# Reordered seams of a fused attention and mixture-of-experts kernel, and an end on centred expert weights

## The chip, the cores and the metric

The kernel runs on one core of one Trainium2 chip. The metric is the device time of one execution in microseconds. Before the change it is 480.32 us, the median of 3 runs (479.0 to 481.94).

## What is computed

The reference takes x (4 sequences of 1024 tokens, width 128) and a conditioning vector for each sequence. Only the parts that matter here are shown; every matrix is small (128 wide), there are 16 heads of 8 channels, and 8 experts with hidden width 512, of which each token uses 2.

```python
mod = (_silu(L0_c) @ L0_wmod).reshape(L0_c.shape[0], 6, 1, -1)
sa, ca, ga, sb, cb, gb = (mod[:, 0], mod[:, 1], mod[:, 2], mod[:, 3], mod[:, 4], mod[:, 5])
ga = (2 * (ga >= 0) - 1) * jnp.maximum(jnp.abs(ga), 0.25)
gb = (2 * (gb >= 0) - 1) * jnp.maximum(jnp.abs(gb), 0.25)
h = _layernorm(x, axis=-1) * (1 + ca) + sa
x = x + ga * _L0_attn_ref(h, ...)        # gated linear attention: q, k, v, decays, per-head key norms
h = _layernorm(x, axis=-1) * (1 + cb) + sb
x = x + gb * _L0_ffn_ref(h, ...)
...
# in _L0_ffn_ref: softmax over 8 logits, top 2, weights divided by their sum + EPS_GATE
for e in range(num_experts):
    h = jax.nn.gelu(xf @ W1[e] + b1[e], approximate=False)
    y = h @ W2[e] + b2[e]
    out = out + cw[:, e:e + 1] * y
mu = out.mean(axis=-1, keepdims=True)
var = out.var(axis=-1, keepdims=True)
out = (out - mu) / jnp.sqrt(var + EPS_LN) * gamma + beta
```

The last normalisation has no memory of a row's mean, and a common factor of its two expert outputs changes it only through EPS_LN.

## The kernel before

Five engines run programs written out by hand: PE (matrix products), DVE and ACT (elementwise), POOL (elementwise, and the indirect DMAs), SP (the other DMAs). Each takes its own instructions strictly in the order of the code; they meet only through named semaphores (`wait_ge`). A step n (0 to 7, `NT` = 8) is 128 tokens of each of the 4 sequences: one tile of 128 partitions by 512 columns.

**Projections.** DVE computes row statistics (`row_statistics`, L904), POOL the inverse deviations (`inverse_deviations`, L1359, a power of four columns), DVE normalises (`normalize`, L916, the line of the trace is L922), PE transposes (L614), DVE modulates (L931), PE multiplies (`projections`, L617: decays L622, q L625, k L627, keys and values by token L632), and ACT evacuates the five results (`a_step`, L367). POOL squares the keys (`squares`, L1353), DVE sums them, and POOL raises the sums of the first step to the power -0.5 (`first_inverse_norms`, L1365, line L1369), four times 16 columns. DVE runs one step ahead with the normalisation, so a late inverse deviation stops DVE, and through it PE. Between the transposes of step 1 and the projections of step 0, PE does the modulation products (L651 to L654), which need the second half of the weights. ACT's last `a_step(7)` stands behind `spread_values(0)`, `keep_decays(0)` and `spread_decay(0)` (L504 to L508).

**Attention steps.** The recurrence is computed by chunks of 32 tokens. DVE turns gates into decay matrices by a scan (`decay_rows`, L1018, 512 columns) and weighs PE's scores by them (`weigh`, L1033). PE then multiplies by the values (`weighted_values`, L703) and adds what comes from the carried state (`state_terms`, `take_state_terms`, L1038). The step 0 is written out by hand (DVE L1163 to L1204); at its end DVE does the reciprocal of the key norms of all other steps (L1191, 448 columns), the clamp of the second gain (`clamp_gain`), the router weights and their centring (L1195, L1196), and then the state terms of step 0, behind a wait for the decays that ACT keeps (`keep_decays(1)`, L388). `dve_step` for steps 1 to 7 follows; it begins with `add_values` (L1047). Beside it POOL scatters the tokens of the step before to their experts' places in DRAM (`send_rows`, L1402, 8 indirect DMAs a step).

**Experts.** After the last step DVE counts rows for each expert and writes the table of 72 row blocks (L1234 to L1255); SP waits for all scatters and loads blocks of 128 rows (`load_rows`, L326). A block is transposed (PE L845, DVE L1275), multiplied by W1 (PE L853), biased (DVE L1280), put through the gelu (ACT L556), multiplied by W2 (PE L860), biased with b2 (DVE L1285), and scattered by POOL to the token's pair of rows in `y_rows` (L1471). ACT copies the expert's W1, b1 and b2 for each block from the table `wtab` (L551). W2 lies in `w2s`, 4096 columns.

**The end.** SP waits until every pair is stored and loads the pairs, step by step, 4 DMAs of 128 KB each (L346). For a step ACT scales the first of the two outputs by its share (`share`, L575), DVE adds the second by its share (`sum_rows`, L1312) and takes mean and variance (L1058, L1063), ACT takes the root (L581), DVE the reciprocal and the mean product (L1328, L1330), ACT applies both (`scale_sums`, L588), DVE multiplies by gamma and the gain (L1337) and adds to x (L1339), and SP stores (L351). The parts are staggered: in iteration n, DVE does the sum of step n, the factors of n-1 and the residual of n-2.

## Time and profile before

| | |
|---|---|
| median of the runs | 480.32 us |
| the profiled execution, its own time | 478.27 us |
| its span, first to last instruction | 476.4 us |
| PE, DVE, ACT, POOL busy | 66%, 73%, 51%, 48% of the span |
| mean granted clock of PE | 0.804 |

The span goes by four parts: projections until about 60 us, attention steps until about 236 us, routing until 256.5 us, the experts until 430 us, and the end. Busy time is a share of each engine's own span; what decides is which engine or transfer the others wait for in each part. A row of the timeline gives the start and the length in us, the engine, the line, the instruction with its shapes (x4 are four alike), and in brackets how long the engine was idle before and what released it. The line numbers are those of the kernel before.

### The profile page before, as it was taken

The page shows a single profiled execution, that of the slowest core. Times are in us where ns is not written, and L with a number is a line of the kernel's source. Part 1 is how long each engine was busy: PE and PEld are TensorE (multiplying, and loading weights), DVE is VectorE, ACT ScalarE, POOL GpSimd, SP SyncE. Part 2 cuts the span into 40 slices and gives each one's busy share as a digit, 9 for nine tenths or more (in the row PEclk, how much of TensorE's full clock was granted, in tenths as well). Part 3 has the DMA queues.
Part 4 walks back from the last instruction along what each step waited for, and adds up shares of the span by engine and source line. Part 5 has one row for each costly group of instructions (what it writes and reads, how often), then busy time and mean ns, then how long its engine had stood idle before and what let it go on. Part 6 is the DMA issues. An engine that isn't in the chain of part 4 may idle for free.

```text
span 476.4 us, 16319 instructions
## 1 busy us (share of the span) xinstructions
PE 315.8 (66%) x5548; PEld 257.1 (54%) x5549; DVE 346.5 (73%) x1153; ACT 244.7 (51%) x479; POOL 229.8 (48%) x218
## 2 busy tenths in 40 slices
PE   1797788387666786676404978887889999890000
PEld 1554444265445555454304878787888888880000
DVE  5588569799999999996641756666666666662996
ACT  1173486246746546543304555655565655652873
POOL 2056820116878878786770454565544444441000
PEclk9997998666776655757555999999999999996555
DMA  8901600204234642911121121121212212115933
GB/s 207 166 1 23 165 2 14 78 14 104 57 101 125 209 114 78 291 31 38 47 76 36 46 61 50 51 55 48 61 46 59 58 48 61 53 38 134 219 89 88
DMA packets 42755, 38.62 MB, mean 81 GB/s; under 512 B 10045, under 2 KB 36160, under 8 KB 42704
## 3 DMA queue, kind: packets, MB, share of 16 engines
q1 hardware_dynamic: 35184, 27.51, 23.6%
q0 software_dynamic: 4352, 8.47, 5.6%
q10 hardware_dynamic: 3168, 1.94, 1.5%
q8 instruction: 35, 0.57, 0.5%
q14 instruction: 16, 0.13, 0.1%
HBM read 25.75 MB, written 12.67 MB: 81 GB/s over the span
## 4 chain that ended last, share of the span: by engine, by line
DMA 14%; PE 14%; DVE 13%; issue 11%; POOL 3%; ACTq 2%; SPq 1%; ACT 1%; DVEq 1%; POOLq 0%
DMA work<-sorted_rows 13%; PE ps L853 9%; DVE work L1270 2%; PE ps L845 2%; DVE work L1312 2%; POOL sorted_rows L1402 2%; DVE work L1058 2%; DVE work L1268 2%; PE ps L712 1%; PE ps4x L860 1%; ACTq L536 1%; PE ps4x L724 1%; DVE work L1337 1%; DVE work L1280 1%; DVE work L1063 1%
## 5 line engine op out<-in xcount | busy, mean ns | idle before, releaser
L1471 POOL DMA_INDIRECT y_rows<-work x72 | 70.9, 985 | 98.9 <-DVE work L1285 93.7
L1402 POOL DMA_INDIRECT sorted_rows<-h2x,pos x64 | 71.2, 1112 | 26.1 <-issue 16.8
L853 PE MATMUL ps<-work,gz 128*128 128x128 f32 x576 | 80.9, 284 | 0.1
L860 PE MATMUL ps4x<-kv,work 128*128 x576 | 77.8, 278 | 0.9 <-ACT work L556 0.9
L1280 DVE TENSOR_TENSOR work<-ps,gz 128x512 f32<-128x512 f32 x72 | 49.6, 689 | 39.1 <-PE ps L853 39.1
L556 ACT ACTIVATE work<-work 128x512 f32<-128x512 f32 x72 | 45.4, 630 | 60.4 <-DVE work L1280 37.8
L853 PEld LDWEIGHTS ps<-work,gz 128*128 128x128 f32 x576 | 71.5, 195 | 2.5 <-issue 0.3
L860 PEld LDWEIGHTS ps4x<-kv,work 128*128 128x128 f32 x576 | 70.6, 193 | 1.3 <-issue 1.3
L551 ACT ACTIVATE gz<-qk 128x644 f32 x72 | 53.2, 740 | 16.0 <-issue 13.9
L1018 DVE TENSOR_TENSOR_SCAN work<-work,diag 128x512 f32<-128x512 f32 x32 | 45.3, 1421 | 0.0
L845 PE MATMUL ps<-ct,work 128*128 128x128 f32 x72 | 22.0, 306 | 34.7 <-DMA work<-sorted_rows 34.7
L1275 DVE COPY work<-ps 128x128 f32<-128x128 f32 x72 | 20.5, 285 | 31.1 <-PE ps L845 30.8
L845 PEld LDWEIGHTS ps<-ct,work 128*128 128x128 f32 x72 | 10.3, 143 | 41.6 <-issue 32.0
L712 PE MATMUL ps<-work 128*32 128x32 f32 x1024 | 17.2, 237 | 14.7 <-issue 9.1
L421 ACT ACTIVATE work<-work,ct 128x512 f32<-128x512 f32 x32 | 20.5, 710 | 9.2 <-DVE mod L1193 8.0
L712 PEld LDWEIGHTS ps<-work 128*32 128x32 f32 x1024 | 15.3, 149 | 16.2 <-issue 9.9
L1285 DVE TENSOR_TENSOR work<-ps4x,gz 128x128 f32<-128x128 f32 x72 | 20.5, 285 | 1.9 <-PE ps4x L860 1.9
L1033 DVE TENSOR_TENSOR work<-work,ps4x 128x512 f32<-128x512 f32 x32 | 21.3, 667 | 0.1
L408 ACT ACTIVATE work<-qk,ct 128x512 f32<-128x512 f32 x32 | 21.4, 723 | 0.0
L439 ACT ACTIVATE work<-ps,ct 128x128 f32<-128x128 f32 x32 | 10.2, 482 | 20.8 <-PE ps L683 20.8
L461 ACT ACTIVATE work<-xs,work 128x128 f32<-128x128 f32 x32 | 13.2, 482 | 14.2 <-issue 9.7
L1357 POOL TENSOR_TENSOR work<-kv 128x512 f32<-128x512 f32 x8 | 8.4, 1046 | 25.1 <-ACT kv L376 25.1
(200 smaller groups left out, 655.8 us busy)
## 6 DMA issues: line engine op xcount, KB each, us to landing
work<-a_rows SPq DMA_DIRECT2D x64, 128.0 KB
work<-sorted_rows SPq DMA_DIRECT2D x72, 65.0 KB, 1.8
qk<-y_rows SPq DMA_DIRECT2D x32, 128.0 KB, 4.1
qk<-in_w SPq DMA_DIRECT2D x1, 2048.0 KB
out_x<-xs SPq DMA_DIRECT2D x32, 64.0 KB, 1.8
y_rows<-work POOLq DMA_INDIRECT x72, 2.3
xs<-in_x SPq DMA_DIRECT2D x4, 256.0 KB, 8.1
sorted_rows<-h2x,pos POOLq DMA_INDIRECT x64
```

The source lines that it names most:

```text
L408: last = nc.scalar.activation(Qx[m][:, h * W:(h + 1) * W], step_view(qT, n), ACT.Copy, scale=CA["head_of"][:, h:h + 1])
L551: nc.scalar.activation(w1e[m], wtab[:, bass.ds(e * EW, EW)], ACT.Copy).then_inc(S("w1e_ready"), 1)
L556: nc.scalar.activation(ge[m], h1[m], ACT.Gelu).then_inc(S("gelu_ready"), 1)
L712: last = nc.tensor.matmul(dst, ab[n % 2 * B + b][:, h * C:(h + 1) * C], v[:, :, (h % HG) * HD:(h % HG + 1) * HD], start=True, stop=True)
L845: nc.tensor.transpose(ps[m][:, 0:P], xg[m4][:, 0:P], ident).then_inc(S("Tx_done"), 1)
L853: last = nc.tensor.matmul(ps[2 + m][:, c * P:(c + 1) * P], w1e[m4][:, c * P:(c + 1) * P], xTe[m], start=True, stop=True)
L860: last = nc.tensor.matmul(ps[4 + m][:, 0:P], ge[m][:, c * P:(c + 1) * P], w2s[:, bass.ds(e * F + c * P, P)], start=(c == 0), stop=(c == FC ...
L1018: nc.vector.tensor_tensor_scan(ab[t % 8], ab[t % 8], diag[:, :], 0.0, ALU.mult, ALU.add).then_inc(S("E_ready"), 1)
L1033: nc.vector.tensor_tensor(e, e, rowbank[:, :, 0:P], ALU.mult).then_inc(S("P_ready"), 1)
L1280: V.tensor_tensor(h1[m].rearrange("p (c t) -> p c t", c=FC), ps[2 + m][:, :].rearrange("p (c t) -> p c t", c=FC), w1e[m4][:, F:F + FC].uns ...
L1402: nc.gpsimd.indirect_dma_start(sorted_rows, bass.IndirectOffsetOnAxis(ap=pos[q % 2][:, k * B + b:k * B + b + 1], axis=0), h2x[q % 2][:, b, ...
L1471: nc.gpsimd.indirect_dma_start(y_rows, bass.IndirectOffsetOnAxis(ap=idy[m].bitcast(I32), axis=0), ye[m], None, bounds_check=bound, oob_is_ ...
```

## The change

It has six parts.

- PE does the projections of step 0 ahead of the transposes of step 1 and of the modulation products.
- POOL does each inverse deviation ahead of the power of the key norms, and `decayed_keys(0, 0)` ahead of the squares of steps 6 and 7.
- ACT does `a_step(7)` ahead of `keep_decays(0)`, `decay_gates(1)` and `spread_decay(0)`, and `keep_decays(1)` ahead of `spread_values(1)`. PE's `weighted_values(0)` waits for the first centring only.
- DVE takes the state terms of step 0 ahead of the reciprocal and the clamp, and the wait for the kept decays moves behind them and behind a decay scan.
- DVE subtracts from every row of W2 and from b2 its mean, between routing and experts: two reductions and two multiply-adds, over 8 x 128 and 32 x 128 columns. So an expert output has mean zero by itself.
- At the end DVE forms y1 + r y2, with r the ratio of the two gate weights, ACT squares and sums it (`accum_out`, written to PSUM), DVE adds the mean square to EPS_LN times the squared sum of the gate's terms, ACT takes the root, and DVE multiplies by the reciprocal and by gamma in one instruction and adds to x. The pairs are loaded in groups of 1, 1, 2 and 4 steps, half of each group by SP and half by ACT, and the last step is stored by both.

```diff
+        y_v = y_rows.rearrange("(b m i k) d -> b i m (k d)", b=B, i=C, k=2)
+        out_v = out.rearrange("b (n c i) d -> n b i c d", c=NC, i=C)
+        Y_GROUPS = ((0, 1), (1, 2), (2, 4), (4, NT))
+        def load_pairs(eng, half):
+            for m in range(4):
+                eng.wait_ge(S(f"y_stored{m}"), 16 * (NB // 4))
+            for g, (lo, hi) in enumerate(Y_GROUPS):
+                wait(eng, S(f"rows_in{g}"), 16 * (NB // 4))
+                for b in range(2 * half, 2 * half + 2):
+                    eng.dma_start(qk_flat[b * C:(b + 1) * C, lo * 2 * W:hi * 2 * W].rearrange("p (m w) -> p m w", w=2 * P),
+                                  y_v[b, :, lo * NC:hi * NC]).then_inc(S(f"rows_in{g}"), 16)
+        def store_out(eng, half, first, last):
+            for n in range(first, last):
+                eng.wait_ge(S("x3_ready"), n + 1)
+                for b in range(2 * half, 2 * half + 2):
+                    eng.dma_start(out_v[n, b], rows_of(xs[:, n], b)).then_inc(S("out_stored"), 16)
...
-            for m in range(4):
-                sp.wait_ge(S(f"y_stored{m}"), 16 * (NB // 4))
...
-            for n in range(NT):
...
-                for b in range(B):
-                    sp.dma_start(rows_of(qk_flat[:, n * 2 * W:(n + 1) * 2 * W], b), y_v[n, b]).then_inc(S(f"rows_in{m}"), 16)
-            out_v = out.rearrange("b (n c i) d -> n b i c d", c=NC, i=C)
-            for n in range(NT):
-                sp.wait_ge(S("x3_ready"), n + 1)
-                for b in range(B):
-                    sp.dma_start(out_v[n, b], rows_of(xs[:, n], b)).then_inc(S("out_stored"), 16)
+            load_pairs(sp, 0)
+            for n in range(NT - 1):
+                store_out(sp, 0, n, n + 1)
+                store_out(sp, 1, n, n + 1)
+            store_out(sp, 0, NT - 1, NT)
...
             spread_values(0)
+            a_step(NT - 1)
             keep_decays(0, ps[6:8])
+            decay_gates(1)
             act.wait_ge(S("slots_zeroed"), 2)
             spread_decay(0)
-            a_step(NT - 1)
-            decay_gates(1)
...
             spread_decay(1)
+            keep_decays(1, (ps[0], ps[2]))
             spread_values(1)
-            keep_decays(1, (ps[0], ps[2]))
...
+            act.wait_ge(S("centred"), 1)
...
-            def deviation(n, m):
...
+            def squares(n):
+                act.wait_ge(S("pair_ready"), n + 1)
+                wait(act, S("square_ready"), n - 1)
+                for b in range(B):
+                    u = n * B + b
+                    last = nc.scalar.activation(ps[4 * (n % 2) + b][:, 0:P], ysum[n % 4][:, b * P:(b + 1) * P], ACT.Square, accum_out=squares_of[:, u:u + 1])
+                last.then_inc(S("square_ready"), 1)
+            def deviation(n):
                 act.wait_ge(S("varC"), n + 1)
...
-            def scale_sums(n, m):
...
-                for b in range(B):
-                    last = nc.scalar.activation(ysum[m][:, b * P:(b + 1) * P], ysum[m][:, b * P:(b + 1) * P], ACT.Identity,
...
-                last.then_inc(S("scaledC"), 1)
+                wait(act, S("rstdC"), n - 3)
+                nc.scalar.activation(stdC[n % 4], squares_of[:, n * B:(n + 1) * B], ACT.Sqrt).then_inc(S("stdC"), 1)
+            load_pairs(act, 1)
             for n in range(NT):
-                share(n, n // 4, n % 4)
-                if n >= 1: deviation(n - 1, (n - 1) % 4)
-                if n >= 2: scale_sums(n - 2, (n - 2) % 4)
-            deviation(NT - 1, 3)
-            scale_sums(NT - 2, 2)
-            scale_sums(NT - 1, 3)
+                squares(n)
+                if n >= 1: deviation(n - 1)
+            deviation(NT - 1)
+            store_out(act, 1, NT - 1, NT)
...
             transposes(0)
+            projections(0)
             transposes(1)
...
             last.then_inc(S("mod_done"), 1)
-            projections(0)
             for n in range(2, NT):
...
+            pe.wait_ge(S("wc_ready"), 1)
+            weighted_values(0)
             pe.wait_ge(S("wc_ready"), 2)
-            weighted_values(0)
...
+                if isinstance(i, int):
+                    pe.wait_ge(S("centred"), 2)
...
             decay_rows(1, 1)
-            dve.wait_ge(S("kn_ready"), 1)
-            nc.vector.reciprocal(rest, rest).then_inc(S("rk_ready"), 1)
-            clamp_gain(1, mod, mod[:, 2])
-            nc.vector.tensor_scalar(mod[:, 1], mod[:, 1], 1.0, None, ALU.add).then_inc(S("mod_ready"), 1)
             dve.wait_ge(S("centre_done"), 2)
             nc.vector.scalar_tensor_tensor(out=wgc[:, :], in0=ps[2][:, 0:B * E], scalar=-1.0 / P, in1=wgc[:, :], op0=ALU.mult, op1=ALU.add)
             nc.vector.tensor_tensor(lgc[:, :], ps[2][:, B * E:(B + 1) * E], bgs[:, :], ALU.add).then_inc(S("wc_ready"), 1)
...
             nc.vector.tensor_scalar(basebf[:, :], CA["expert_base"], 1.0 / P, None, ALU.mult)
             nc.vector.tensor_copy(onesb[:, :], CA["ones"]).then_inc(S("bf_ready"), 1)
             dve.wait_ge(S("a_stored"), 16 * NC * 2)
+            take_state_terms(0)
+            dve.wait_ge(S("kn_ready"), 1)
+            nc.vector.reciprocal(rest, rest).then_inc(S("rk_ready"), 1)
+            clamp_gain(1, mod, mod[:, 2])
+            nc.vector.tensor_scalar(mod[:, 1], mod[:, 1], 1.0, None, ALU.add).then_inc(S("mod_ready"), 1)
+            decay_rows(1, 2)
             dve.wait_ge(S("td_done"), 2)
             dve.wait_ge(S("ef_ready"), 2)
-            take_state_terms(0)
-            decay_rows(1, 2)
...
-                then(V.reciprocal(tw1, tws))
-                then(V.tensor_tensor(tw2, tw1, lgx3[:, :, E], ALU.mult))
+                then(V.scalar_tensor_tensor(out=eps_of, in0=tws, scalar=EPS_LN, in1=tws, op0=ALU.mult, op1=ALU.mult))
+            def centre(t, sums, k):
+                V.tensor_reduce(sums, t, AX, ALU.add).then_inc(S("row_sums"), 1)
+                dve.wait_ge(S("row_sums"), k + 1)
+                V.scalar_tensor_tensor(out=t, in0=sums.unsqueeze(2).to_broadcast(list(t.shape)), scalar=-1.0 / D, in1=t, op0=ALU.mult, op1=ALU.add).then_inc(S("centred"), 1)
+            dve.wait_ge(S("w1_in"), 16 * 3)
+            centre(wtab.rearrange("p (e w) -> p e w", e=E)[:, :, F + FC:EW], b2_sums, 0)
+            dve.wait_ge(S("w2_in"), 16)
+            centre(w2s.rearrange("p (r d) -> p r d", d=D), w2_sums, 1)
...
+            def combine(n):
+                g = 0 if n < 1 else 1 if n < 2 else 2 if n < 4 else 3
+                dve.wait_ge(S(f"rows_in{g}"), 16 * (NB // 4 + B))
+                wait(dve, S("x3_ready"), n - 3)
+                y = ysum[n % 4]
+                for b in range(B):
+                    u = n * B + b
+                    last = V.scalar_tensor_tensor(out=y[:, b * P:(b + 1) * P], in0=qk_flat[:, u * 2 * P + P:(u + 1) * 2 * P], scalar=lgx3[:, u, E:E + 1],
+                                                  in1=qk_flat[:, u * 2 * P:u * 2 * P + P], op0=ALU.mult, op1=ALU.add)
+                last.then_inc(S("pair_ready"), 1)
+            def variance(n):
+                dve.wait_ge(S("square_ready"), n + 1)
+                at = slice(n * B, (n + 1) * B)
+                V.scalar_tensor_tensor(out=squares_of[:, at], in0=squares_of[:, at], scalar=1.0 / D, in1=eps_of[:, at], op0=ALU.mult, op1=ALU.add).then_inc(S("varC"), 1)
+            def residual(n):
                 dve.wait_ge(S("stdC"), n + 1)
...
+                V.reciprocal(rstdC[n % 4], stdC[n % 4]).then_inc(S("rstdC"), 1)
                 dve.wait_ge(S("rstdC"), n + 1)
...
-            def residual(n, m):
+                y = ysum[n % 4]
+                for b in range(B):
+                    v = y[:, b * P:(b + 1) * P]
+                    last = V.scalar_tensor_tensor(out=v, in0=v, scalar=rstdC[n % 4][:, b:b + 1], in1=GB[0], op0=ALU.mult, op1=ALU.mult)
+                last.then_inc(S("scaledC"), 1)
                 dve.wait_ge(S("scaledC"), n + 1)
-                y = ysum[m].rearrange("p (b w) -> p b w", b=B)
...
-                V.tensor_tensor(step_view(xs, n), step_view(xs, n), ysum[m], ALU.add).then_inc(S("x3_ready"), 1)
+                V.tensor_tensor(step_view(xs, n), step_view(xs, n), y, ALU.add).then_inc(S("x3_ready"), 1)
             dve.wait_ge(S("beta_added"), NT)
             for n in range(NT):
-                sum_rows(n, n % 4)
-                if n >= 1: norm_factors(n - 1, (n - 1) % 4)
-                if n >= 2: residual(n - 2, (n - 2) % 4)
-            norm_factors(NT - 1, 3)
-            residual(NT - 2, 2)
-            residual(NT - 1, 3)
+                combine(n)
+                if n >= 1: variance(n - 1)
+                if n >= 2: residual(n - 2)
+            variance(NT - 1)
+            residual(NT - 2)
+            residual(NT - 1)
...
             for n in range(2, 5):
                 squares(n)
+                inverse_deviations(n + 3)
                 first_inverse_norms(n - 2)
-                inverse_deviations(n + 3)
             first_inverse_norms(3)
             pool.wait_ge(S("rk0_ready"), B)
             values(0)
-            for n in range(5, NT):
+            squares(5)
+            decayed_keys(0, 0)
+            for n in range(6, NT):
                 squares(n)
-            decayed_keys(0, 0)
```

POOL, from the squares of step 2 on, in the kernel before: `work<-kv` are squares of the keys, `rk<-rk,epst` the power of 16 key norms, `rstd<-ve,epst` the inverse deviations of one step.

```order
L1357 TENSOR_TENSOR work<-kv 128x512
L1369 TENSOR_TENSOR rk<-rk,epst 128x16
L1363 TENSOR_TENSOR rstd<-ve,epst 128x4
L1357 TENSOR_TENSOR work<-kv 128x512
L1369 TENSOR_TENSOR rk<-rk,epst 128x16
L1363 TENSOR_TENSOR rstd<-ve,epst 128x4
```

The same place after the change:

```order
L1376 TENSOR_TENSOR work<-kv 128x512
L1382 TENSOR_TENSOR rstd<-ve,epst 128x4
L1388 TENSOR_TENSOR rk<-rk,epst 128x16
L1376 TENSOR_TENSOR work<-kv 128x512
L1382 TENSOR_TENSOR rstd<-ve,epst 128x4
L1388 TENSOR_TENSOR rk<-rk,epst 128x16
```

The inverse deviations of steps 5 to 7 stood behind a power, and now stand in front of it.

DVE between the two decay scans of step 1, before; `rk` are the key norms of steps 1 to 7, `mod` the modulation rows, `wgc` the router weights, and `work<-ps4x,ef` the state terms of step 0.

```order
L1191 RECIPROCAL rk<-rk 128x448
L962 SCALAR_TENSOR_TENSOR work<-mod 128x128
L963 TENSOR_SCALAR work<-mod 128x128
L965 TENSOR_SCALAR work<-work 128x128
L967 SCALAR_TENSOR_TENSOR mod<-work 128x128
L1193 TENSOR_SCALAR mod<-mod 128x128
L1195 SCALAR_TENSOR_TENSOR wgc<-ps,wgc 128x32
L1196 TENSOR_TENSOR lgc<-ps,bgs 128x8
L1197 CAST beforeb<-ct 128x128
L1198 TENSOR_SCALAR basebf<-ct 128x8
L1199 CAST onesb<-ct 128x128
L1038 TENSOR_TENSOR work<-ps4x,ef 128x512
```

The same after the change:

```order
L1201 SCALAR_TENSOR_TENSOR wgc<-ps,wgc 128x32
L1202 TENSOR_TENSOR lgc<-ps,bgs 128x8
L1203 CAST beforeb<-ct 128x128
L1204 TENSOR_SCALAR basebf<-ct 128x8
L1205 CAST onesb<-ct 128x128
L1048 TENSOR_TENSOR work<-ps4x,ef 128x512
L1209 RECIPROCAL rk<-rk 128x448
L972 SCALAR_TENSOR_TENSOR work<-mod 128x128
L973 TENSOR_SCALAR work<-mod 128x128
L975 TENSOR_SCALAR work<-work 128x128
L977 SCALAR_TENSOR_TENSOR mod<-work 128x128
L1211 TENSOR_SCALAR mod<-mod 128x128
```

The six instructions on `rk` and `mod` moved behind the router weights and the state terms.

DVE at the end, one whole step before; `qk` holds the pairs, `xs` the tokens.

```order
L1312 SCALAR_TENSOR_TENSOR work<-qk,work 128x128 x4
L1058 BN_STATS work<-work 128x6 x4
L1063 BN_AGGR work<-work 128x2 x4
L1321 TENSOR_SCALAR work<-work 128x4
L1328 RECIPROCAL work<-work 128x4
L1330 SCALAR_TENSOR_TENSOR work<-work 128x4
L1337 TENSOR_TENSOR work<-work 128x512
L1339 TENSOR_TENSOR xs<-xs,work 128x512
```

One whole step after the change:

```order
L1337 SCALAR_TENSOR_TENSOR work<-qk,work 128x128 x4
L1345 SCALAR_TENSOR_TENSOR work<-work 128x4
L1350 RECIPROCAL work<-work 128x4
L1355 SCALAR_TENSOR_TENSOR work<-work 128x128 x4
L1358 TENSOR_TENSOR xs<-xs,work 128x512
```

The statistics and the mean product are gone, and the product by gamma is now four instructions that take the reciprocal with it.

## Rows read from the trace of the kernel before

**Rows 1.** Stretches: PE, PEld, DVE, ACT, POOL busy; clock, DMA share, GB/s.

```profile
40.00:42.00 2.00, 1.66 (x13) 0.95 (x13) 1.93 (x12) 0.00 (x0) 2.00 (x1) 0.51 0.00 0
40.00:60.00 20.00, 17.25 (x78) 10.56 (x78) 14.08 (x50) 7.77 (x15) 13.32 (x8) 0.83 0.45 111
130.00:150.00 20.00, 12.16 (x510) 9.28 (x510) 19.55 (x58) 11.13 (x27) 16.60 (x15) 0.76 0.29 85
472.40:476.40 4.00, 0.00 (x0) 0.00 (x0) 0.00 (x0) 0.00 (x0) 0.00 (x0) 0.50 0.45 108
```

**Rows 2.** Timeline, projections: start, us, engine, instruction, [idle before, releaser].

```profile
34.21 1.13 PE L625 MATMUL ps<-work,wqs 128*128 128x512 f32 x2
...
34.47 2.90 POOL L1369 TENSOR_TENSOR rk<-rk,epst 128x16 f32<-128x16 f32 x1
...
38.45 1.84 DVE L922 TENSOR_SCALAR work<-xs,mv,rstd 128x128 f32<-128x128 f32 x4 [1.63 <-POOL rstd L1363]
...
41.97 2.08 PE L625 MATMUL ps<-work,wqs 128*128 128x512 f32 x2
...
53.77 1.11 DVE L922 TENSOR_SCALAR work<-xs,mv,rstd 128x128 f32<-128x128 f32 x4 [3.76 <-POOL rstd L1363]
```

**Rows 3.** Timeline of DVE at the first attention step.

```profile
83.13 2.92 DVE L1191 RECIPROCAL rk<-rk 128x448 f32<-128x448 f32 x1
...
92.24 0.69 DVE L1038 TENSOR_TENSOR work<-ps4x,ef 128x512 f32<-128x512 f32 x1 [3.43 <-ACT ef L393]
...
93.98 0.66 DVE L1047 TENSOR_TENSOR work<-work,ps 128x512 f32<-128x512 f32 x1
```

**Rows 4.** Timeline of routing and the first expert row block.

```profile
240.92 0.42 DVE L1239 TENSOR_REDUCE work<-work 128x8 f32<-128x256 f32 x1
...
242.52 0.76 DVE L1246 TENSOR_TENSOR work<-work 128x576 f32<-128x576 f32 x1
...
243.97 0.75 DVE L1248 TENSOR_REDUCE work<-work 128x72 f32<-128x576 f32 x1
...
249.47 0.96 POOL L1402 DMA_INDIRECT sorted_rows<-h2x,pos  x1 [0.30 <-issue]
...
256.54 0.29 DVE L1275 COPY work<-ps 128x128 f32<-128x128 f32 x1 [10.87 <-PE ps L845]
```

**Rows 5.** Timeline of DVE in one step of the end.

```profile
460.54 1.13 DVE L1312 SCALAR_TENSOR_TENSOR work<-qk,work 128x128 f32<-128x128 f32 x4
...
461.70 0.87 DVE L1058 BATCH_NORM_STATS2 work<-work 128x6 f32<-128x128 f32 x4
...
463.02 0.17 DVE L1321 TENSOR_SCALAR work<-work 128x4 f32<-128x4 f32 x1
...
463.38 0.69 DVE L1337 TENSOR_TENSOR work<-work 128x512 f32<-128x512 f32 x1
...
464.71 1.13 DVE L1312 SCALAR_TENSOR_TENSOR work<-qk,work 128x128 f32<-128x128 f32 x4
```

**Rows 6.** Timeline of ACT at the last projections.

```profile
62.57 0.54 ACT L393 ACTIVATE ef<-ps4x 128x64 f32<-128x64 f32 x4
...
64.33 0.26 ACT L369 ACTIVATE fz<-ps 128x128 f32<-128x128 f32 x1
```

**Rows 7.** Costliest groups on the page: the decay scans (512 columns).

```profile
L1018 DVE TENSOR_TENSOR_SCAN work<-work,diag 128x512 f32<-128x512 f32 x32 | 45.3, 1421 | 0.0
```

**Rows 8.** Timeline: one scatter of rows on POOL during the attention steps.

```profile
159.85 1.91 POOL L1402 DMA_INDIRECT sorted_rows<-h2x,pos  x1 [0.30 <-issue]
```

**Rows 9.** Timeline: four copies with a scale on ACT at the end.

```profile
456.70 1.26 ACT L575 ACTIVATE work<-qk,work 128x128 f32<-128x128 f32 x4
```

**Rows 10.** Engines by stretch, as rows 1: full transfer queues.

```profile
8.00:10.00 2.00, 0.00 (x0) 0.00 (x0) 1.25 (x9) 0.00 (x0) 0.01 (x1) 1.00 1.06 284
434.00:435.00 1.00, 0.00 (x0) 0.00 (x0) 0.00 (x0) 0.00 (x0) 0.00 (x0) 0.50 0.78 244
437.00:448.00 11.00, 0.00 (x0) 0.00 (x0) 9.18 (x45) 9.47 (x28) 0.00 (x0) 0.50 1.14 219
```

43 lines of the change are left out of this document (5 added, 38 removed).

## The prediction

> **What bounds the kernel now.** I read the stages first, in the view of engines by stretches. In the attention steps, as 130 to 150 us, DVE is busy for 19.55 of 20 us [rows 1]: whatever reaches them earlier on DVE leaves them earlier by the same amount. The change leaves their instructions alone, and the 72 expert blocks too. It works at four seams around them, so I then read the timeline and the waits at each.
>
> In the projections DVE waits for POOL's inverse deviations, 1.63 us in front of the normalisation at 38.45 and 3.76 us in front of the one at 53.77; POOL has a power of 16 columns ahead of them that takes 2.90 us [rows 2]. Behind the first of these waits PE's granted clock is 0.51, the lower of its two levels (1.2 of 2.4 GHz) [rows 1], and the same pair of q products takes 2.08 us instead of 1.13 [rows 2]. At 82 to 94 us DVE does the reciprocal of 448 columns and the clamp first, and then waits 3.43 us for the decays that ACT keeps [rows 3]. Between routing and experts DVE is idle for 10.87 us while rows land [rows 4]. At the end DVE takes 4.17 us a step, back to back [rows 5], and 4.0 us pass after its last instruction until the stores have landed [rows 1].
>
> **First stage, up to the reciprocal: minus 7.7 us.** PE's projections of step 0 now stand ahead of the second transposes and of the modulation products. They cost the same work at another time: step 1's modulation on DVE, and the normalisation of step 2 queued behind it, wait for the second transposes, so most of the head start is lost; by the normalisation of step 4 I keep 1.2 us. On POOL the inverse deviations now precede the power. For step 5 its inputs are there at 34.4, so DVE's wait of 1.63 us goes. PE's idle time there shrinks from 2.4 to 0.7 us. I take it that the clock then stays at the upper level; the step's products hold three pairs of such size, so it gains three times 0.95, 2.8 us. Walking on step by step, the last normalisation starts at 46.9 instead of 53.77: 6.9 us. What is late next there is POOL's queue itself (squares and powers back to back), which the walk holds: it has the squares of step 5 done at 52.4, and DVE's first decay scans start behind them at 53.1.
>
> ACT's a_step(7) moves ahead of keeping and spreading the first decays: 62.57 to 64.33 [rows 6], 1.8 us, at what PE's gate products, POOL's last squares and DVE's first weighing wait for. That makes 8.5 us at the first weighing. The moved evacuations still stand ahead of ACT's gates, through which PE passes, so 0.8 of it is given back: 7.7 us at the reciprocal. POOL's decayed keys now wait for DVE's scan with the squares of steps 6 and 7 behind them; those are wanted only 2 us later, nothing. Bounds: the two long waits and their clock only partly gone, 4; everything kept, 9.5.
>
> **First attention step: minus 3.4 us.** DVE's order is now: router weights (0.6 us), state terms (0.65), reciprocal (2.92), clamp (2.2), scan (1.2), then the wait. Before, 10.85 us pass from the start of the reciprocal to that of the first addition [rows 3]; without the wait of 3.43 they are 7.4. The wait for the kept decays stays as an instruction, in front of the first addition. PE's weighted values now need only the first of the centrings, so they start some 5.6 us earlier, and turning the decays and keeping them on ACT (now ahead of spreading the values) end about 3.5 us before DVE is there. Spreading the values ends 2 us later against this order than before, and its reader, the state updates of step 1, comes 10 us after. Bounds: 2.5 to 3.4; nothing of it excludes the full amount.
>
> **Centring on DVE: plus 0.4 us.** Reductions of 256 and 576 columns take 0.42 and 0.75 us, so one column costs 1.03 ns and an instruction 0.16; a multiply with two SBUF inputs costs the same, 0.76 for 576 [rows 4]. Two passes over 1024 columns and two over 4096 make 2 x 1.21 + 2 x 4.38 = 11.2 us. The cover is the 10.87 us of idle time, so 0.3 stands out, and semaphores make it 0.4. ACT's first expert copy waits for the 1024 columns only, done at 248.1, some 4 us before it runs; PE's first second-layer product needs the rest, and comes behind two blocks of first-layer work and a gelu. Lower bound 0. Upper bound: the multiply pass costs as a scan, 1.42 us for 512 columns [rows 7], 2.8 ns each, so 5120 columns take 14 instead of 5.4 us: plus 9.
>
> POOL issues its last scatters beside this; one takes 0.96 us in the quiet [rows 4] and up to 1.91 beside DVE's scans [rows 8]. One of them meets the 1.2 us multiply: at most 0.9 us, which I keep for the range. The Trainium skill (SBUF — State Buffer, "Who interferes with whom") says that a DVE instruction with two SBUF inputs contends with a GpSimd instruction that reads SBUF, and that a reduction never does; by it the reductions cost POOL nothing, and the 4.4 us multiply would matter only for what POOL still reads after 252.5. By the rule alone this sum would stay at plus 0.4.
>
> **The end: minus 3.5 us.** From DVE's step of 4.17 us go the statistics and their aggregation (461.70 to 463.02, 1.32), the mean product (0.08) and the single gamma multiply (0.69); four fused multiplies come, at the 1.16 us of the first four [rows 5]. The new step is 3.24 us. ACT gives up two groups of four and gets one of four squares with a row sum. No row shows that form; four copies take 1.26 us [rows 9], so I take 1.6 and bound it by 1.2 and, with a read of the sum behind each, 3.3. With the 0.2 us root that is still about one step of DVE: at most 0.3 us a step, four times.
>
> But half of the pairs now come in one group, which the combination of step 4 needs whole. From 437 to 448 the queues are full at 219 GB/s [rows 10]. The pairs are 4.19 MB and their data starts at 434.0 with 244 GB/s; so the last lands at 452.7, in the new order as in the old, only that step 4 may not start before. The chain by computing alone would be there at 447.3. So: 452.7, three steps of 3.24, then 7.4 for the last step and the two residuals behind it (7.7 before) gives 469.8 instead of 472.4: 2.6 us. The second issuing queue halves the four issues of 0.43 us behind the last residual: 0.9. Sum 3.5. Bounds: reads at 284 GB/s, as the two queues together moved at 8 to 10 us [rows 10], land at 448.8: 3.9 us more.
>
> The Trainium skill (DMA: Bandwidth & Descriptors, "Issuing engines are not separate DMA queues") has it that DMAs from several engines run on the same 16 DMA engines and that only issue time is saved. The row at 284 GB/s moved larger pieces, so it does not settle this; by the rule the forecast's 452.7 stands, by the row it would be 448.8.
>
> **Sum.** 7.7 + 3.4 - 0.4 + 3.5 = 14.2 us. The profiled execution took 478.27 us (span 476.4 and 1.9 around it), so 464.1 against it; the median of the runs shown is 480.32, 2.05 higher, which gives 466.1. I forecast 466.
>
> **Rivals.** (a) The clock falls in the projections all the same: it is at its lower level in many stretches, and PE still has short gaps. Each step at the lower level costs 2.8 us; two of them make 5.6: 471.7. Against it: the gaps that remain are under 2 us. (b) The reads at the end are not the bound: both queues start at once and a group is 4 large transfers. At 284 GB/s: 462.2. Against it: the same 1 KB pieces, and the DMA share is above 1. (c) Centring costs as a scan: 466.1 + 8.6 = 474.7. Against it: the multiply of 576 columns. (d) Slower: the pairs, read whole by two queues, come much slower than by one. Rate falls below 127 GB/s and the gain is gone (4.19 MB in 33.0 us, landing at 467); at 108 GB/s, the rate of the stretch with the last stores [rows 1], they need 38.8 us and land at 472.8, 20.1 later: 486.2. For it speaks only that large groups leave DVE waiting for all; against it, nothing in the 219 GB/s depends on one queue. (e) The reordering does not reach the steps, since POOL holds the first stage by its own work: then only 3.4 + 3.1 us come, 473.8. For it: POOL is busy for 13.3 of the 20 us from 40 to 60 [rows 1].
>
> **How the numbers follow.** Forecast 0.58, (a) 0.13, (b) 0.11, (c) 0.05, (e) 0.09, (d) 0.02, no gain for another reason 0.02. The range reaches from (b) with the best first stage, 460, to 473, which holds (a) and most bounds of the first stage, and leaves out (c), (d) and most of (e). A measurement of this kernel tells about 1%, 4.8 us, from no change: faster by that 0.94, within 0.04, slower 0.02.
>
> **What would show it.** The waits of DVE for the inverse deviations under 1.5 us in all, and the clock at 1.00 through the second half of the projections. The reciprocal at 76.7 us instead of 83.1, in its new place behind the state terms, no wait of DVE for the kept decays, and the first addition at 83 instead of 94. Reductions and multiplies of 1.2 and 4.4 us filling the idle time before the experts, the first block 10.5 to 11 us earlier than before. At the end a wait of DVE for the last group of pairs, landing some 18.7 us after the first data, and steps of 3.2 us behind it. Wrong would be: a first addition later than 87, a wait of DVE for the squares, multiplies above 5 us, or steps at the end set by ACT.

## The result, and the profile after

The kernel after takes 460.19 us (median of 4 runs, 458.77 to 461.38), the kernel before 480.06 us in runs of the same job (4 runs): ratio 0.958, 95% interval 0.954 to 0.963. The forecast was 466 with a range of 460 to 473. The profiled execution of after took 461.38 us, its span is 459.4 (before: 478.27 and 476.4), so the pair of profiles shows 17.0 of the 19.9 us between the medians. The rest lies in which executions were profiled: 1.8 us under its median before, 1.2 us over it after.

Five marks of the timeline cut both spans: DVE's first weighing (before 68.72, after 61.52), the first addition of the attention steps, the last one (224.76 and 214.91), the issue of the first load of pairs (432.89 and 423.05), and the end.

| stretch | before | after | change | forecast |
|---|---|---|---|---|
| start to the first weighing | 68.72 | 61.52 | -7.20 | -8.5 |
| to the first addition | 25.26 | 21.75 | -3.51 | -2.6 |
| to the last addition | 130.78 | 131.64 | +0.86 | 0 |
| to the first load of pairs | 208.13 | 208.14 | 0.0 | +0.4 |
| to the end | 43.5 | 36.35 | -7.16 | -3.5 |
| sum | 476.4 | 459.4 | -17.0 | -14.2 |

The forecast had 8.5 us at the first weighing and gave 0.8 of them back (its 7.7), and then 3.4 for the wait: 2.6 from the first weighing to the first addition.

The same stretches of after as in [rows 1], in the view of engines by stretches:

```profile
40.00:42.00 2.00, 2.00 (x9) 1.51 (x8) 1.88 (x9) 1.47 (x3) 2.00 (x2) 1.00 0.08 14
40.00:60.00 20.00, 18.19 (x105) 11.17 (x117) 15.12 (x42) 13.42 (x30) 16.70 (x11) 1.00 0.47 112
130.00:150.00 20.00, 13.92 (x510) 10.26 (x510) 19.27 (x56) 11.02 (x25) 16.35 (x15) 0.66 0.57 158
456.40:459.40 3.00, 0.00 (x0) 0.00 (x0) 0.00 (x0) 0.00 (x0) 0.00 (x0) 0.50 0.50 120
```

PE is busy for 18.2 of 20 us at the upper clock level, where before it had 17.3 at a mean of 0.83. The attention steps still belong to DVE (19.3 of 20 us), and the tail behind the last instruction is 3.0 instead of 4.0 us.

DVE of after in the timeline, answering to [rows 2, 3]:

```profile
21.17 1.36 DVE L941 TENSOR_SCALAR work<-ps,modT 128x128 f32<-128x128 f32 x4 [5.32 <-PE ps L621]
...
36.60 1.10 DVE L932 TENSOR_SCALAR work<-xs,mv,rstd 128x128 f32<-128x128 f32 x4
...
47.71 1.11 DVE L932 TENSOR_SCALAR work<-xs,mv,rstd 128x128 f32<-128x128 f32 x4
...
53.95 0.69 DVE L946 TENSOR_REDUCE rk<-work 128x64 f32<-128x512 f32 x1 [3.01 <-POOL work L1376]
...
61.52 0.68 DVE L1043 TENSOR_TENSOR work<-work,ps4x 128x512 f32<-128x512 f32 x1
...
76.43 0.68 DVE L1048 TENSOR_TENSOR work<-ps4x,ef 128x512 f32<-128x512 f32 x1
77.03 2.94 DVE L1209 RECIPROCAL rk<-rk 128x448 f32<-128x448 f32 x1
...
83.27 0.66 DVE L1057 TENSOR_TENSOR work<-work,ps 128x512 f32<-128x512 f32 x1
```

The waits for the inverse deviations are gone from both normalisations. The one that is late next is the key sum, 3.01 us for POOL's squares. The state terms at 76.43 wait for nothing.

Between routing and experts, answering to [rows 4, 8]:

```profile
235.72 1.22 DVE L1276 TENSOR_REDUCE work<-qk 128x8 f32<-128x1024 f32 x1
...
236.97 1.23 DVE L1278 SCALAR_TENSOR_TENSOR qk<-work,qk 128x1024 f32<-128x1024 f32 x1
237.08 1.96 POOL L1421 DMA_INDIRECT sorted_rows<-h2x,pos  x1 [0.30 <-issue]
238.12 4.41 DVE L1276 TENSOR_REDUCE work<-kv 128x32 f32<-128x4096 f32 x1
239.34 0.96 POOL L1421 DMA_INDIRECT sorted_rows<-h2x,pos  x1 [0.30 <-issue]
...
242.56 4.42 DVE L1278 SCALAR_TENSOR_TENSOR kv<-work,kv 128x4096 f32<-128x4096 f32 x1
...
246.91 0.28 DVE L1295 COPY work<-ps 128x128 f32<-128x128 f32 x1
```

The four instructions fill 235.72 to 246.98. The first row block comes 9.6 us earlier than before (10.5 to 11 forecast), since the attention steps took 0.86 us more. One scatter met the two-input multiply and took 1.96 us; the one beside the reduction took 0.96.

The end, answering to [rows 5, 9]; the first two rows are the two queues' loads:

```profile
423.05 3.96 SPq L283 DMA_DIRECT2D qk<-y_rows  x8
423.06 4.02 ACTq L283 DMA_DIRECT2D qk<-y_rows  x8
427.24 1.14 DVE L1337 SCALAR_TENSOR_TENSOR work<-qk,work 128x128 f32<-128x128 f32 x4 [7.24 <-DMA qk<-y_rows]
...
429.76 1.14 DVE L1337 SCALAR_TENSOR_TENSOR work<-qk,work 128x128 f32<-128x128 f32 x4 [1.38 <-DMA qk<-y_rows]
...
433.54 1.14 DVE L1337 SCALAR_TENSOR_TENSOR work<-qk,work 128x128 f32<-128x128 f32 x4 [2.57 <-DMA qk<-y_rows]
...
436.66 1.13 DVE L1337 SCALAR_TENSOR_TENSOR work<-qk,work 128x128 f32<-128x128 f32 x4
...
437.82 0.28 ACT L591 ACTIVATE ps4x<-work 128x128 f32<-128x128 f32 x1 [1.73 <-DVE work L1337]
437.99 1.14 DVE L1355 SCALAR_TENSOR_TENSOR work<-work 128x128 f32<-128x128 f32 x4
438.04 0.19 ACT L591 ACTIVATION_READ_ACCUMULATOR ps4x<-work 128x1 f32 x1
...
439.77 1.13 DVE L1337 SCALAR_TENSOR_TENSOR work<-qk,work 128x128 f32<-128x128 f32 x4
```

The combination of step 4 at 439.77, in front of which I had forecast a wait, waits for nothing. It starts 16.72 us behind the first issue. The waits that are left stand at the first three combinations, the third (2.57 us) for the group of steps 2 and 3. DVE's step is 3.11 us. ACT needs 1.3 us for four squares, each with a row of 0.19 us for reading its sum.

### The profile page after: what moved, and what is told of

The parts are those of the page before. It is cut to its first block, busy times and chain, and to the rows that moved or that the text cites. A ratio compares the mean times of both kernels' runs of the same rounds, so it can differ in the third digit from the quotient of the medians.

```text
span 459.4 us, 16261 instructions
## 1 busy us (share of the span) xinstructions
PE 314.5 (68%) x5548; PEld 255.9 (56%) x5549; DVE 348.6 (76%) x1108; ACT 231.7 (50%) x479; POOL 232.3 (51%) x218
## 3 DMA queue, kind: packets, MB, share of 16 engines
q10 hardware_dynamic: 5632, 4.17, 3.2%
## 4 chain that ended last, share of the span: by engine, by line
DMA 16%; PE 15%; DVE 12%; issue 11%; POOL 4%; SPq 1%; DVEq 1%; ACTq 0%; ACT 0%; POOLq 0%
DMA work<-sorted_rows 14%; PE ps L861 9%; POOL sorted_rows L1421 4%; PE ps L853 3%; DVE work L1290 2%; DVE work L1355 2%; DMA qk<-y_rows 2%; DVE work L1288 2%; DVE work L1337 1%; PE ps4x L870 1%; PE ps L719 1%; PE ps4x L731 1%; DVE work L1300 1%; DVE work L1043 1%; DVE xs L1358 1%
## 5 line engine op out<-in xcount | busy, mean ns | idle before, releaser
L1421 POOL DMA_INDIRECT sorted_rows<-h2x,pos x64 | 72.9, 1139 | 26.9 <-issue 16.8
L1295 DVE COPY work<-ps 128x128 f32<-128x128 f32 x72 | 20.6, 286 | 19.8 <-PE ps L853 19.4
L1405 POOL TENSOR_TENSOR work<-kv,work 128x256 f32<-128x256 f32 x16 | 11.8, 735 | 18.6 <-DVE work L1028 12.5
L707 PE MATMUL ps4x<-work,qk 32*32 32x128 f32 x1024 | 20.4, 362 | 0.0
```

The source lines that it names most:

```text
L1421: nc.gpsimd.indirect_dma_start(sorted_rows, bass.IndirectOffsetOnAxis(ap=pos[q % 2][:, k * B + b:k * B + b + 1], axis=0), h2x[q % 2][:, b, ...
```

## The experiments

The pairs of profiles differ by noise of their own, so the tests of one stage are read at the marks above, not by the whole time. All kernels are after with one edit; end_only has all the reorderings undone. "End" is the span behind the first issue of pairs; the ratio is to before, with its 95% interval.

| run | median us | ratio | modulation of step 1 | first addition | end |
|---|---|---|---|---|---|
| after | 460.19 | 0.958 (0.954 to 0.963) | 21.17 | 83.27 | 36.35 |
| after_again | 458.91 | 0.957 (0.953 to 0.960) | 20.23 | 82.33 | 35.8 |
| undo_pool_order | 468.57 | 0.974 (0.967 to 0.981) | 21.46 | 91.66 | 36.8 |
| undo_first_products | 460.58 | 0.960 (0.953 to 0.966) | | 82.88 | 35.4 |
| undo_act_order | 459.58 | 0.958 (0.952 to 0.964) | 19.81 | 83.04 | 35.9 |
| undo_dve_order | 462.59 | 0.963 (0.957 to 0.969) | 21.10 | 86.80 | 36.4 |
| no_centring | 458.65 | 0.958 (0.952 to 0.964) | 20.33 | 82.44 | 35.5 |
| end_only | 473.18 | 0.989 (0.982 to 0.995) | | 95.39 | 35.8 |
| one_queue_large | 466.32 | 0.975 (0.969 to 0.980) | 19.69 | 81.79 | 42.0 |
| one_queue_small | 463.35 | 0.968 (0.962 to 0.974) | 19.68 | 81.76 | 41.0 |
| two_queues_small | 462.40 | 0.966 (0.960 to 0.971) | 21.03 | 83.14 | 37.5 |
| one_queue_across | 490.63 | 1.024 (1.017 to 1.030) | 20.10 | 82.20 | 67.5 |
| two_queues_same_rows | 465.47 | 0.970 (0.966 to 0.974) | 19.63 | 81.73 | 42.2 |
| same_partitions_other_source | 465.96 | one run | 20.47 | 82.58 | 41.7 |
| other_partitions_same_source | 462.04 | one run | 20.76 | 82.86 | 37.9 |
| pool_adds | 466.19 | 0.973 (0.968 to 0.979) | 20.64 | 82.73 | 42.3 |
| finer_groups | 460.44 | 0.960 (0.953 to 0.966) | 22.02 | 84.11 | 36.2 |
| finest_groups | 458.96 | 0.958 (0.954 to 0.961) | 20.18 | 82.29 | 35.5 |
| finest_early_table | 457.75 | 0.955 (0.951 to 0.959) | 19.70 | 81.80 | 34.1 |

**How far equal kernels differ: after_again.** Nothing is edited.

> The kernel after, unchanged. Theory A (kernels with the same head differ in their profiles by when the weights arrive): the modulation of step 1, which started at 19.8 to 21.2 us in kernels with this head, and the first addition, 81.8 to 83.3 us, move together, and the stretch between them is 62.0 to 62.1 us; the end from the first issue is 36.1 to 36.6 us. Theory B (the end varies too): an end outside of this. The median lies within 1 us of 460.2.

The modulation of step 1 and the first addition moved together: 62.10 us apart in after, here, and, within 0.02, in each of the 12 other kernels that leave the head as it is. The start varies by up to 2.4 us (19.63 to 22.02). The end was 35.8, below what I had allowed, so it varies too, at the waits for the first groups: in the eight kernels whose end is that of after (the first eight of the table) it is 35.4 to 36.8. A difference of up to 1.3 us between two single profiles of the end tells nothing.

**POOL's order: undo_pool_order.**

```diff
-                inverse_deviations(n + 3)
                 first_inverse_norms(n - 2)
+                inverse_deviations(n + 3)
...
-            squares(5)
-            decayed_keys(0, 0)
-            for n in range(6, NT):
+            for n in range(5, NT):
                 squares(n)
+            decayed_keys(0, 0)
```

> The kernel after with POOL's order of before: each power of the key norms ahead of the next inverse deviations, and the decayed keys of step 0 behind all squares. My theory (this order is what made DVE wait, and the clock fell behind it): waits of DVE for the inverse deviations of 1.5 us and 3.5 us come back, PE's clock drops in some stretch of 38 to 60 us, and the first addition comes 4 to 6 us later than in after (83.3). Rival (the gain of the first stage came from the other three reorderings, POOL's wait hides behind them): the first addition within 1 us of after.

DVE in the timeline of this kernel, and its 40 to 60 us in the view by stretches:

```profile
38.68 1.75 DVE L932 TENSOR_SCALAR work<-xs,mv,rstd 128x128 f32<-128x128 f32 x4 [1.71 <-POOL rstd L1382]
...
53.35 1.11 DVE L932 TENSOR_SCALAR work<-xs,mv,rstd 128x128 f32<-128x128 f32 x4 [2.57 <-POOL rstd L1382]
...
68.59 0.69 DVE L946 TENSOR_REDUCE rk<-work 128x64 f32<-128x512 f32 x1 [3.92 <-POOL work L1376]
```

```profile
40.00:60.00 20.00, 16.09 (x65) 9.04 (x66) 15.28 (x50) 6.23 (x13) 14.42 (x8) 0.77 0.47 111
```

Both waits and the lower clock are back, and the first addition comes 8.4 us later (8.1 beyond the start's 0.3), more than I had put on it. The first weighing is at 69.62, so without POOL's order the other three reorderings win nothing in the first stage: it is the one that frees the rest.

**PE's head start: undo_first_products.**

```diff
             transposes(0)
-            projections(0)
             transposes(1)
...
             last.then_inc(S("mod_done"), 1)
+            projections(0)
```

> The kernel after with PE's projections of step 0 back behind the transposes of step 1 and the modulation products. My theory: that head start was worth 1.2 us, so the first addition comes 1.2 us later than in after (83.3), with the clock at 1.00 as after. Rival A (in after DVE idles 5.3 us in front of step 1's modulation, which now waits for those projections, so the move costs as much as it gives): within 0.5 us of after, or earlier. Rival B (PE's gap at the modulation products drops the clock when the projections don't fill it): over 3 us later, with a granted clock below 1 in 20 to 40 us.

```profile
23.73 1.37 DVE L941 TENSOR_SCALAR work<-ps,modT 128x128 f32<-128x128 f32 x4 [4.86 <-PE ps L621]
26.08 1.12 DVE L932 TENSOR_SCALAR work<-xs,mv,rstd 128x128 f32<-128x128 f32 x4 [0.98 <-POOL rstd L1382]
```

The third normalisation starts at 26.08 in this kernel and at 26.16 in after, the first addition 0.39 us earlier. But this profile also started earlier: PE's first transposes stand at 10.87 here and at 11.62 in after. From them to the first addition it is 72.01 us here and 70.78 to 72.32 in the 14 kernels with the head of after, 71.43 in the mean. So the head start shows 0.6 us, half of the 1.2 that I gave it, and inside the spread, so that it can't be told from nothing. That fits Rival A better than my theory: the head start trades PE's idle time against DVE's 5.32 us.

The rows of PE show what it trades besides. The products that come first are the slow ones in both orders. In after the two q products of step 0 take 2.08 us and the first eight modulation products 1.06; in undo_first_products, where the modulation products come first, these take 2.07 and the q products 1.13. Over all of step 0's products but the decays, after loses 2.2 us, and over the modulation products it wins 2.0. The granted clock is 1.00 from 11 to 60 us in both profiles, so it does not show the cause.

**ACT's order: undo_act_order.**

```diff
             spread_values(0)
-            a_step(NT - 1)
             keep_decays(0, ps[6:8])
-            decay_gates(1)
             act.wait_ge(S("slots_zeroed"), 2)
             spread_decay(0)
+            a_step(NT - 1)
+            decay_gates(1)
```

> The kernel after with ACT's evacuation of the last projections back behind keeping and spreading the first decays. My theory: 1.8 us later at PE's gate products, 0.8 of it kept less by the gates, so the reciprocal and the first addition 1.0 to 1.8 us later than in after. Rival (DVE's queue, busy with its decay scans, sets the first weighing): less than 0.4 us later.

Its start was 1.36 us earlier than in after, its first addition 0.23: 1.13 us lost, in front of the last key sum, for which DVE waits 1.44 us here and 0.31 in after. My theory holds at its lower end. The row of this kernel:

```profile
60.25 0.69 DVE L946 TENSOR_REDUCE rk<-work 128x64 f32<-128x512 f32 x1 [1.44 <-POOL work L1376]
```

**DVE's order: undo_dve_order.** The reciprocal, the clamp and the two waits stand where they stood before, and PE waits for both centrings.

```diff
             decay_rows(1, 1)
+            dve.wait_ge(S("kn_ready"), 1)
+            nc.vector.reciprocal(rest, rest).then_inc(S("rk_ready"), 1)
...
+            dve.wait_ge(S("td_done"), 2)
+            dve.wait_ge(S("ef_ready"), 2)
             take_state_terms(0)
```

> The kernel after with DVE's order of before at the first attention step (reciprocal and clamp ahead of router weights and state terms, the wait for the kept decays ahead of the state terms) and PE's wait for both centrings in front of the first weighted values. My theory: the wait of DVE for the kept decays of 3.4 us comes back, less what ACT's new order (kept decays ahead of spreading the values) takes from it, 2.0 to 3.4 us; the first addition 2 to 3.4 us later than in after. Rival (ACT's order alone removed the wait): less than 1 us later.

```profile
85.06 0.69 DVE L1047 TENSOR_TENSOR work<-ps4x,ef 128x512 f32<-128x512 f32 x1 [3.51 <-ACT ef L406]
```

3.53 us later, the whole wait, 0.1 above what I had allowed: ACT's order takes nothing from it. What DVE's order does and what PE's wait for both centrings does is not told apart.

**Centring: no_centring.** The two reductions, the two multiplies and the waits for them are left out, so the expert outputs keep their mean.

> The kernel after without the centring of W2 and b2: the two reductions and two multiplies of 11.2 us and the waits for them are left out, so the expert outputs keep their mean and the last normalisation is not that of the reference. My theory: the cover is 10.87 us, so it cost 0 to 0.4 us: from the last attention step's first addition to the issue of the first pair load 207.7 to 208.1 us, where after has 208.14. Rival (the scatters on POOL that met the two-input multiply, 1.96 instead of 0.96 us, delayed the rows, and the weights' load finds DVE late): 1 us or more shorter.

DVE's first copy of a row block:

```profile
245.67 0.29 DVE L1290 COPY work<-ps 128x128 f32<-128x128 f32 x1 [10.85 <-PE ps L852]
```

It starts 31.75 us behind the last addition (213.92), in before 31.78, and in all 18 kernels with centring 31.96 to 32.02: there centring costs 0.2 us. The last scatter ends 25.64 us behind the last addition instead of 26.65, so the 1 us that the one scatter lost is real.

How much arrives at the end of the stage is not shown. From the last addition to the first load of pairs it takes 207.52 us, where before, which has no centring either, has 208.13, after 208.14, and the 18 kernels with centring 207.75 to 208.87. It is below all of these, by 0.2 to 1.4 us, but it is one profile.

**The end alone: end_only.** All reorderings of PE, POOL, ACT and DVE are undone; centring and the new end stay.

> The kernel after with all reorderings of PE, POOL, ACT and DVE in the projections and the first attention step undone; centring and the new end stay. Parts add up: first addition at 93.5 to 94.5 us, the end 36.3 to 36.8 us long, the whole 472.5 to 474 against a before of 480. Rival (what the last attention steps, routing and experts gave back, 0.9 us, came from the new start): then the stretch from the first addition to the first pair load is 0.9 us shorter than in after.

473.18 us, as counted from the parts. The first addition came at 95.39, 0.9 later than expected; 0.7 of it is a later start (PE's first transposes at 12.00, in before at 11.33). The end was 35.8. So head and end add up within the spread. Its stretch from the first to the last addition is 131.20 us, and the 14 kernels with the head of after have 130.07 to 131.77: the 0.86 us that after seemed to give back there is no more than their spread.

**Why the pairs come faster.** Four kernels cross queues with sizes and partitions.

In one_queue_large SP loads all sequences and ACT none:

```diff
-                for b in range(2 * half, 2 * half + 2):
+                for b in range(B):
...
-            load_pairs(act, 1)
```

In two_queues_small each step and sequence is a DMA of 128 KB, while DVE still waits for the group; one_queue_small is this with SP alone:

```diff
+                for n in range(lo, hi):
+                    for b in range(2 * half, 2 * half + 2):
+                        eng.dma_start(qk_flat[b * C:(b + 1) * C, n * 2 * W:(n + 1) * 2 * W].rearrange("p (m w) -> p m w", w=2 * P),
+                                      y_v[b, :, n * NC:(n + 1) * NC]).then_inc(S(f"rows_in{g}"), 16)
```

In one_queue_across SP alone loads a chunk of 32 tokens of all sequences with each DMA:

```diff
+        y_m = y_rows.rearrange("(b m i k) d -> m b i (k d)", b=B, i=C, k=2)
...
+                for m in range(lo * NC, hi * NC):
+                    eng.dma_start(qk_flat[:, m * 2 * P:(m + 1) * 2 * P], y_m[m]).then_inc(S(f"rows_in{g}"), 16)
```

> SP issues all sixteen loads of pairs (groups of 1, 1, 2 and 4 steps, one DMA for each sequence and group); ACT only stores its half of the last step. In the kernel after, the pairs' data came at 263 to 351 GB/s and the combination of step 4 started 16.7 us behind the first issue, without a wait. Theory A, the size of the DMAs sets the rate: as after, over 300 GB/s, end (first issue to end of span) 36.3 to 36.8 us. Theory B, the second queue sets it: the rate falls to the 219 GB/s of the kernel before, 4.19 MB need 19.1 us, DVE waits about 3 us for the last group, end 39.5 to 40.5 us. Theory C, it is neither, but SP's waits of the kernel before for a landing before it issued the step four later: as after.

> SP alone issues 32 loads of 128 KB, in the order of the kernel before, but without its waits for the landing of the step four earlier; DVE waits for the groups of after. By A and by B: 219 GB/s, last group landed 18 to 19 us behind the first issue and later, DVE waits about 3 us for it, end 39.5 to 40.5 us. By C: the rate is 285 GB/s or so (issue of 0.48 us each is 273 GB/s), end 37 us or less.

> SP and ACT issue 16 loads each of 128 KB, one for each step and sequence, but DVE waits for the same groups as after. Issue of 16 at 0.48 us ends 7.7 us behind the first, so issue is no bound. Theory A (size of the DMAs sets the rate): 219 to 230 GB/s, DVE waits about 3 us for the last group, end 39.5 to 40.5 us. Theory B (the second queue sets it): over 300 GB/s, end 36.3 to 37 us. Theory C (neither): as after.

> SP alone loads the pairs, 32 DMAs of 128 KB as in the run with one queue and small DMAs, but each goes over all 128 partitions (one chunk of 32 tokens of all four sequences, 256 columns) instead of the 32 partitions of one sequence. Theory A, the rate follows how many partitions are written at a time (the DMAs of two queues reach two sequences' partitions, those of one queue one): over 270 GB/s, and DVE's wait for the last group, 3.54 us with one queue and small DMAs, goes. Theory B, the queue itself sets the rate: 207 to 216 GB/s again and a wait of 3 to 4 us.

Six microseconds of the reading, 7 us behind the first issue, in the view by stretches; the last figure is GB/s, the one before it the mean busy share of the DMA engines. After:

```profile
430.00:436.00 6.00, 0.00 (x0) 0.00 (x0) 3.40 (x15) 4.05 (x19) 0.00 (x0) 0.50 1.10 340
```

One queue, large DMAs:

```profile
428.60:434.60 6.00, 0.00 (x0) 0.00 (x0) 2.12 (x11) 2.77 (x10) 0.00 (x0) 0.50 1.14 204
```

One queue, small DMAs:

```profile
428.00:434.00 6.00, 0.00 (x0) 0.00 (x0) 2.22 (x11) 2.90 (x11) 0.00 (x0) 0.50 1.15 212
```

Two queues, small DMAs:

```profile
429.90:435.90 6.00, 0.00 (x0) 0.00 (x0) 2.57 (x11) 4.07 (x20) 0.00 (x0) 0.50 1.08 328
```

One queue, each DMA across all partitions:

```profile
428.50:434.50 6.00, 0.00 (x0) 0.00 (x0) 1.14 (x4) 1.28 (x8) 0.00 (x0) 0.50 0.27 95
```

The size of the DMAs makes next to nothing, the second queue, with partitions of its own, everything: 204 and 212 against 328 and 340 GB/s. The busy share of the DMA engines does not tell the two apart: 1.14 and 1.15 at the low rate, 1.10 and 1.08 at the high one. Nor do SP's waits in before for earlier landings set the rate, for one_queue_small has none of them and moves 212. With one queue the wait that I had forecast is there, 4.26 and 3.54 us in front of the combination of step 4:

```profile
444.03 1.14 DVE L1336 SCALAR_TENSOR_TENSOR work<-qk,work 128x128 f32<-128x128 f32 x4 [4.26 <-DMA qk<-y_rows]
```

With two queues and small DMAs the end is still 1.2 us longer than in after: ACT's issue takes 8.88 instead of 4.02 us, and its first squares stand behind it.

The run across all partitions did not answer its question. It has a cause of its own, for 95 GB/s at a busy share of 0.27 is not a full path: it is about 4 of 16 engines, and the outermost dimension of these DMAs is the 4 sequences. The Trainium skill (DMA: Bandwidth & Descriptors, "Rules for kernel authors") says that an outermost dimension of fewer than 16 confines a DMA to at most that many engines; the share agrees.

So it stayed open whether the queue raises the rate or the partitions: SP writes sequences 0 and 1 (partitions 0 to 63), ACT 2 and 3 (64 to 127). In two_queues_same_rows both queues load the same sequence at a time, half of the columns each:

```diff
+                at, to = (2 * lo + (hi - lo) * half) * 2, (2 * lo + (hi - lo) * (half + 1)) * 2
+                for b in range(B):
+                    eng.dma_start(qk_flat[b * C:(b + 1) * C, at * 2 * P:to * 2 * P].rearrange("p (m w) -> p m w", w=2 * P),
+                                  y_v[b, :, at:to]).then_inc(S(f"rows_in{g}"), 16)
```

Then source and partitions are taken apart: `(b + 2 * half) % B` stands for `b` in the source alone (same_partitions_other_source), or in the partitions alone (other_partitions_same_source).

> As after, two queues and the same groups, but both queues load the same sequence at the same time, the first half of a group's columns by SP and the second by ACT (16 DMAs each, so ACT's issue ends 7.7 us behind the first and its squares start later, as with two queues and small DMAs). Theory A, the rate follows the partitions written at a time: back to 207 to 219 GB/s and a wait of DVE of 3 to 4 us for the last group. Theory B, a second queue as such raises the rate: over 300 GB/s from the third microsecond on, no wait for the last group, end 37 to 38 us from the first issue.

> As the run where both queues load the same sequence (first half of a group's columns by SP, second by ACT), but ACT's DMA takes its data from the sequence two further on in DRAM, while it writes the same 32 partitions as SP's; so the second halves of the pairs are those of another sequence, and the output isn't the reference's. Theory P (the partitions written at a time set the rate): 190 to 221 GB/s and a wait of DVE of about 4 us for the last group, as there. Theory S (the region of DRAM read at a time sets it): over 300 GB/s and no such wait.

> The counterpart: both queues read the same sequence's region of DRAM at the same time, but ACT's DMA writes the 32 partitions of the sequence two further on; again the second halves are mixed up between sequences, and the output isn't the reference's. Theory P (partitions written): over 300 GB/s, no wait for the last group. Theory S (region read): 190 to 221 GB/s and a wait of about 4 us.

Two queues on the same sequence:

```profile
428.20:434.20 6.00, 0.00 (x0) 0.00 (x0) 2.16 (x9) 3.93 (x18) 0.00 (x0) 0.50 1.15 202
```

The same partitions from two places of the source:

```profile
429.40:435.40 6.00, 0.00 (x0) 0.00 (x0) 1.69 (x7) 3.93 (x18) 0.00 (x0) 0.50 1.15 201
```

Other partitions from the same place:

```profile
429.30:435.30 6.00, 0.00 (x0) 0.00 (x0) 1.71 (x7) 3.93 (x18) 0.00 (x0) 0.50 1.05 265
```

The waits in front of step 4 in the first two:

```profile
443.82 1.14 DVE L1338 SCALAR_TENSOR_TENSOR work<-qk,work 128x128 f32<-128x128 f32 x4 [4.17 <-DMA qk<-y_rows]
```

```profile
444.55 1.14 DVE L1338 SCALAR_TENSOR_TENSOR work<-qk,work 128x128 f32<-128x128 f32 x4 [3.24 <-DMA qk<-y_rows]
```

The second queue on the same partitions brings nothing (202 GB/s, a wait of 4.17 us), wherever its data comes from (201, a wait of 3.24). Writing partitions 64 further on brings 265, without that wait. It is less than the over 300 that I expected and than after's 340; what the shared source takes of it stays open, and these two kernels ran once each. So the partitions that are written at a time hold the rate down, and not the queue or the size of a DMA. Whether it is their number, 32 or 64, or that they lie in two halves, these runs do not tell apart: that two neighbours in one half (sequences 0 and 1) would stay at the low rate wasn't tried.

The Trainium skill (SBUF — State Buffer, "Door 1: The DMA port swizzle") has it that 32 or 64 partitions of one half reach 8 of 16 ports, some 218 GB/s, and that the other half lies behind the other 8. The 201 to 219 GB/s of the five kernels that write 32 partitions at a time agree. The Trainium skill, in the section "Can I just issue two DMAs to hit both halves?" of the same page, says no, two such DMAs gain 6%; here two queues on both halves gain 55 to 67% (328 over 212, 340 over 204), and the measurement decides.

**A lighter DVE: pool_adds.** POOL adds to x in DVE's place.

```diff
-                V.tensor_tensor(step_view(xs, n), step_view(xs, n), y, ALU.add).then_inc(S("x3_ready"), 1)
...
+            for n in range(NT):
+                pool.wait_ge(S("scaledC"), n + 1)
+                nc.gpsimd.tensor_tensor(step_view(xs, n), step_view(xs, n), ysum[n % 4], ALU.add).then_inc(S("x3_ready"), 1)
```

> The last addition to x (0.69 us a step on DVE) goes to POOL, idle at the end; its addition of 512 columns took 1.04 us (squares) to 1.31 us (beta). DVE's step falls from 3.11 to 2.45 us from the third combination on. If the computing bounds the end: minus 0.66 for some six steps, plus 0.6 for POOL's slower last addition, so minus 3.4 us against after. If the reads bound it as soon as DVE is faster: the last group landed about 14.3 us behind the first issue, which only costs if the combination of step 4 would come before that; by the count it comes at 15.4, so no wait. If POOL and DVE disturb each other on SBUF (both read two SBUF inputs): DVE's four fused multiplies take over 1.3 instead of 1.14 us and most of the gain goes.

```profile
445.09 2.14 DVE L1337 SCALAR_TENSOR_TENSOR work<-qk,work 128x128 f32<-128x128 f32 x4
445.25 1.30 POOL L1501 TENSOR_TENSOR xs<-xs,work 128x512 f32<-128x512 f32 x1 [2.08 <-DVE work L1355]
```

Beside POOL's 1.30 us the four multiplies take 2.14 instead of 1.13: DVE gives back 1.0 us to save 0.69, and its step is 3.39 instead of 3.11. The third case is what happened. But it is the smaller part of the loss: of the 5.9 us that the end is longer than in after, 2.1 are there when the last addition is done (35.4 us behind the first issue, 33.3 in after). The other 3.8 lie behind it: the span runs on for 4.4 us behind the landing of the last store, with no row in it, and what for stays open.

**Smaller first groups.** Loads of 1, 1, 1, 1 and 4 steps (finer_groups) or 1, 1, 1, 1, 2 and 2 (the others), and one root on ACT ahead of need, so that its table is there: behind ACT's issue, or, in finest_early_table, ahead of it. The edit of finest_early_table:

```diff
-        Y_GROUPS = ((0, 1), (1, 2), (2, 4), (4, NT))
+        Y_GROUPS = ((0, 1), (1, 2), (2, 3), (3, 4), (4, 6), (6, NT))
...
+            nc.scalar.activation(stdC[0], eps_of[:, 0:B], ACT.Sqrt)
             load_pairs(act, 1)
```

> The kernel after with pairs in groups of 1, 1, 1, 1 and 4 steps, still half from each queue, and one root of four numbers on ACT ahead of the first squares, so that its table is loaded while the first pairs come (in after 1.28 us of table load stand between the squares of step 1 and the first root). In after DVE waits 2.57 us in front of the third combination, for two steps' pairs together, and computes without a wait from there. Theory A (that wait is for the second half of the group): the third combination comes 1.0 to 2.0 us earlier, and so does the end: 34.3 to 35.4 us instead of 36.35 from the first issue. Theory B (the rate and the latency of a step's pairs set it, not the grouping): less than 0.5 us.

> The kernel with finer groups, and the last group of four steps split in two. There the third combination came 2.2 us earlier than in after (8.29 instead of 10.49 us from the first issue), but DVE then waited 1.68 us for all four last steps. Theory A (only steps 4 and 5 are needed there, and at over 300 GB/s they are in by then): that wait goes, and the end is 34.2 to 34.9 us from the first issue instead of 36.35. Theory B (ACT's issue of 12 DMAs holds its squares back and DVE waits for them): 35.5 us or more.

> The kernel with groups of 1, 1, 1, 1, 2 and 2 steps, with ACT's early root ahead of its issue of the loads instead of behind it. Behind it, the table load of 1.28 us started at 6.86 us from the first issue and held ACT's first squares back, and DVE waited 2.50 us for them. Theory A (that was the table load and not the issue): the wait shrinks to about 1.2 us, the end from 35.5 to 34.2 to 34.8 us; after had 35.8 and 36.35. Theory B (ACT's issue of 12 DMAs, 6.8 us, is what holds): no change, 35.2 us or more. The median then is 0.5 to 1.5 us under that of after, on the edge of what can be told.

DVE of finer_groups:

```profile
440.53 1.14 DVE L1338 SCALAR_TENSOR_TENSOR work<-qk,work 128x128 f32<-128x128 f32 x4 [1.68 <-DMA qk<-y_rows]
```

ACT and DVE of finest_groups:

```profile
427.52 1.28 ACT L601 ACT_TABLE_LOAD   x1 [11.53 <-DMA qk<-y_rows]
...
430.22 0.16 DVE L1346 SCALAR_TENSOR_TENSOR work<-work 128x4 f32<-128x4 f32 x1 [2.50 <-ACT ps L591]
```

The same with the table ahead:

```profile
415.68 1.28 ACT L600 ACT_TABLE_LOAD   x1
...
428.53 0.16 DVE L1346 SCALAR_TENSOR_TENSOR work<-work 128x4 f32<-128x4 f32 x1 [1.08 <-ACT ps L591]
```

Each removed wait uncovered the next: the third combination came 2.2 us earlier, then the last group was late (1.68), then ACT's squares (2.50), which my own table load had delayed. With it out of the way the end is 34.1 us, 1.7 to 2.3 shorter than in the two profiles of after and 1.4 shorter than the shortest of the eight with its end. The 36.2 and 35.5 of the other two lie inside their spread. The median of 457.75 us is the lowest here, but its interval overlaps those of after: the gain is shown at the end, in one profile, and not in the whole.

## Why the prediction was right, and where it was wrong

**First stage: right in mechanism, too high in two terms.** The measured 7.2 against 7.7 at the reciprocal hides three errors; at the first weighing itself the forecast was 8.5. PE's head start, for which I kept 1.2 us, shows 0.6 or nothing: step 0's products take 2.08 us for the q pair where they come first, 1.13 behind the modulation products. ACT's step is worth 1.1 instead of 1.8, and the 0.8 that I let the gates take back was not taken. POOL's order carries the rest, 8.1 us when it is undone alone: the parts don't add, since the other reorderings can only act once POOL is out of the way. The last normalisation came at 47.71 (forecast 46.9), POOL's squares of step 5 were done at 53.92 (52.4). The clock stayed at 1.00, so rival (a) fell; and so did (e). A wait of DVE for the squares stands among the signs of being wrong, and one is there for POOL's squares of the keys: 3.01 us at 53.95 and 1.50 at 59.50. It overthrows nothing: before had 1.72 and 3.55 us of it, and the walk itself had POOL's queue as what is late next. For ACT's squares DVE waits nowhere in after.

**First attention step: right.** The wait of 3.43 us is gone, the stretch is 3.51 shorter, the first addition comes at 83.27 (forecast 83), and 3.53 us come back when the order is undone.

**Centring: right within what can be told.** The durations are as worked out (11.2 us), rival (c) fell, the scatter lost 1.0 us where 0.9 was the bound. The first row block is late by 0.2 us of the 0.4; behind it the time is 0.0 in the pair of profiles and lost in the spread.

**The end: wrong, 3.5 forecast and 7.16 measured.** The step that failed is "the last lands at 452.7, in the new order as in the old". I took the 219 GB/s of [rows 10] for what the queues carry. It is what they carry while 32 partitions are written at a time. With partitions of both halves written at once, the last group was there when DVE came to it, 16.72 us behind the first issue, where I had 19.8 (3.1 us of the miss). The three steps at 3.11 instead of 3.24 us are 0.4, and the last part at 7.24 instead of 7.4 is 0.2: together the 3.7. I had the other reading as rival (b), with too low a rate and a chance of 0.11, and it gave 462.2. Against it I had held that the DMA share is above 1; that share was 1.14 at 204 GB/s and 1.10 at 340, so it could not speak against a higher rate. The rule that I weighed, that issuing engines share the same 16 DMA engines, is not contradicted (202 GB/s with two queues on the same partitions); what I drew from it did not hold, since the change gave the two queues different partitions. The row at 284 GB/s, which I set aside for its larger pieces, was the warning.

A second step was wrong beneath the first. I had the chain by computing alone at step 4 at 447.3, 14.4 us behind the first issue, and the only wait for a group that I named stood in front of step 4. DVE came there after 16.72 us, with a wait of 2.57 us for the group of steps 2 and 3 in front of the third combination. With the first four steps each in a group of its own, the third combination came 2.2 us earlier. So the higher rate was worth 3.1 us and not the whole 5.4 between the two forecast times, and part of how near the forecast came is two errors against each other.

A wait of DVE for the last group was forecast; in after there is none. It exists in the kernels with one queue or with the same partitions for both, and in finer_groups (1.68 us), where DVE comes there earlier. The stores ended 1.0 us earlier (0.9).

The forecast of 466 was 5.8 us above the median: 2.7 of it is the sum (14.2 against 16.9 from profile to profile), 2.05 is what I added since before's profile lay under its median, and 1.2 is what after's lay over its own, less 0.1 of rounding.

## What to carry to other kernels

Before a transfer rate is carried over to a new order, look which partitions are written at the same time: two queues on the two halves of SBUF moved 328 to 340 GB/s where one queue, or two on the same 32 partitions, moved 201 to 212. When an engine waits at several places for one producer, reorder the producer first and test the other moves with it in place. And when work is handed to an idle engine, price what the giver loses beside it: POOL's addition cost DVE 1.0 us to save 0.69.

## What the runs showed of the hardware that I had not expected

- Four two-input multiplies on DVE take 2.14 instead of 1.13 us when POOL's addition of 1.30 us starts beside them. The Trainium skill (SBUF — State Buffer, "Who interferes with whom") says that such instructions contend with a GpSimd instruction that reads SBUF; by this pair, and by the scatter of 1.96 instead of 0.96 us beside the multiply of 1.23, the trace agrees. Beside the reduction of 4.41 us the scatters stayed at 0.96.
- DMAs with the four sequences outermost moved 95 GB/s at a DMA share of 0.27, and the end took 67.5 us instead of 36.35.
- A row sum on ACT is a row of its own, 0.19 us for each activation, but these rows overlap the activations: four squares with their sums take 1.28 us (428.41 to 429.69), four copies without took 1.26 [rows 9].
- The mean busy share of the DMA engines was 1.05 to 1.15 in the six microseconds of all kernels compared above but the one across, at 201 as at 340 GB/s. A share above 1 is no sign that the rate can't rise.
- The start moves the whole program: the modulation of step 1 started between 19.63 and 22.02 us in kernels with the same head, and the first addition 62.10 us later each time.
